# Comparison windows in PSUM, a staggered projection, a repacked edge pass and earlier loads in a four-layer graph network

## The diff under test

- `window`, the second operand of the comparisons, is read from PSUM and no longer from SBUF, in all passes. In `gat_pass` the weights (`factors`) that scale the gathered rows are written to PSUM by ScalarE and read there.
- `Project`'s second normalisation and product of a chunk run beside the first normalisation of the next chunk, with buffers of their own.
- Pass 5 is a function of its own, `edge_pass`: the one-hot is the stationary operand and messages and edge features, side by side, are the moving one (256 columns); the sums are copied to SBUF and transposed back; messages have two buffers.
- In `gat_pass` the transposed one-hots come from a comparison of edge columns, loaded by a broadcasting DMA, with each partition's lane, and no longer from transposes and copies. The own scores are kept in DRAM. 
- Loads between passes come earlier or in two parts (4 chunks, then 21): the input features during `prepare`; `XT` in `normalise`; `HT` in `gat_output` and `gin_output`. First gathers wait for the index alone, not for cleared regions.
- In `aggregate` the partial sums of a half share one bank.

```diff
                              .rearrange("(p f) -> p f", p=whole)).then_inc(sem, 16)
                 sp.dma_start(to[whole:whole + 1, 0:left], net.dram[name][whole * GPH * GE:E]
                              .rearrange("(p f) -> p f", p=1)).then_inc(sem, 16)
+            for k in range(5):
+                sp.dma_start(net.C[0:SUB, k * 20 * D:(k + 1) * 20 * D].rearrange("p (t f) -> p t f", f=D),
+                             net.dram["x"][k * 2500:(k + 1) * 2500, :]
+                             .rearrange("(t p) f -> p t f", p=SUB)).then_inc(features, 16)
             sp.wait_ge(step, 4)
             sp.dma_start(net.DST[P:P + EP].rearrange("(p f) -> p f", p=GP), dst_f).then_inc(told, 16)
...
-                for k in range(5):
-                    sp.dma_start(Cc[0:SUB, k * 20 * D:(k + 1) * 20 * D].rearrange("p (t f) -> p t f", f=D),
-                                 net.dram["x"][k * 2500:(k + 1) * 2500, :]
-                                 .rearrange("(t p) f -> p t f", p=SUB)).then_inc(s["loaded"], 16)
-            else:
-                sp.dma_start(A[:, 0:N], net.XT).then_inc(s["loaded"], 16)
+            if not first:
+                sp.dma_start(A[:, 0:LEAD * CH], net.XT[:, 0:LEAD * CH]).then_inc(s["loaded"], 16)
+                sp.dma_start(A[:, LEAD * CH:N], net.XT[:, LEAD * CH:N]).then_inc(s["rest"], 16)
             with sp.Fori(0, NCH) as c:
                 sp.wait_ge(s["x_ready"], c + 3)
                 sp.sem_inc(s["carried"], 1)
...
             def add_x(c, k):
+                if isinstance(c, int) and c == LEAD:
+                    dve.wait_ge(s["rest"], 16)
                 nc.vector.tensor_tensor(net.col(A, c), net.col(A, c), net.col(B, c),
                                         ALU.add).then_inc(s["x_ready"], 1)
...
-    NB = 2 * GPH
-    bank_of = lambda h, q, k: net.psum[0:high[k], (h * SG + q) % NB * 512 + k * W:(h * SG + q) % NB * 512 + (k + 1) * W]
+    bank_of = lambda h, q, k: net.psum[0:high[k], h * 512 + (k * SG + q) * W:h * 512 + (k * SG + q + 1) * W]
+    window = net.psum[:, 2 * 512:2 * 512 + W]
...
+                def compare(i, h):
+                    dve.wait_ge(summed[h], (r * NIT + i) * SG + SG)
+                    nc.vector.tensor_tensor(
+                        onehot[:, h * ST:(h + 1) * ST, :],
+                        net.rel_n[:, bass.ds(i * 2 * HALF + h * ST, ST)].unsqueeze(2)
+                        .broadcast_to([P, ST, W]),
+                        window.unsqueeze(1).broadcast_to([P, ST, W]),
+                        ALU.is_equal).then_inc(onehot_ready[h], 1)
...
+def edge_pass(net, table):
+    nc = net.nc
+    A, B, Cc, V = net.A, net.B, net.C, net.nc.vector
+    WIDE = HALF * D
+    rows = [net.work[:, h * HALF * XW:h * HALF * XW + WIDE] for h in range(2)]
+    attr = [B[:, (2 + h) * WIDE:(3 + h) * WIDE] for h in range(2)]
+    msgs = [[B[:, (4 * k + h) * WIDE:(4 * k + h + 1) * WIDE] for h in range(2)] for k in range(2)]
+    both = [[B[:, (2 * k + h) * WIDE:(2 * k + h + 3) * WIDE].rearrange("p (k r) -> p k r", k=3)[:, ::2, :]
+             for h in range(2)] for k in range(2)]
+    onehot = [net.onehot[:, h, :, :] for h in range(2)]
+    staged = [net.wtmp[0:W, h * 512:(h + 1) * 512] for h in range(2)]
+    bank = lambda k: net.psum[:, k * 512:(k + 1) * 512]
+    window = bank(4)[:, 0:W]
...
+                def gather(i, n, k):
+                    pool.wait_ge(index_ready, r * (NIT + 1) + i + 1)
+                    for h in range(2):
+                        pool.wait_ge(message[h], n + 1)
+                        pool.sem_inc(moved, 1)
+                        for t in range(HALF):
+                            pool.indirect_dma_start(
+                                rows[h][:, t * D:(t + 1) * D], None, table,
+                                bass.IndirectOffsetOnAxis(ap=net.index[:, k, h * HALF + t:h * HALF + t + 1], axis=0)
+                            ).then_inc(gathered[h], 16)
+                each(pool, r, gather)
...
+        @block.scalar
+        def _(act):
+            S = nc.scalar
+            for h in range(2):
+                act.sem_inc(copied[h], 1)
+            R = act.value_load(net.rounds[0:1, 0:1], min_val=1, max_val=256)
+            with act.Fori(0, R) as r:
+                act.wait_ge(cleared, r + 1)
+                def turn(i, n, k):
+                    for h in range(2):
+                        act.wait_ge(message[h], n + 2)
+                        S.activation(msgs[k][h], msgs[k][h], ACT.Relu).then_inc(relued[h], 1)
+                        act.wait_ge(packed[h], n + 2)
+                        act.wait_ge(turned[h], n + 1)
+                        S.copy(staged[h], bank(h)[0:W, :]).then_inc(copied[h], 1)
+                each(act, r, turn)
         @block.tensor
         def _(pe):
+            T = nc.tensor
+            for h in range(2):
+                pe.sem_inc(packed[h], 1)
+                pe.sem_inc(turned[h], 1)
             R = pe.value_load(net.rounds[0:1, 0:1], min_val=1, max_val=256)
             with pe.Fori(0, R) as r:
...
+                def add(i, n, k, h):
+                    _, at = nc.values_load_multi_w_load_instructions(
+                        net.base_now[0:1, bass.ds(i * 2 * GPH + h * GPH, GPH)], engines=(mybir.EngineType.DVE,),
+                        min_val=0, max_val=N,
+                        skip_runtime_bounds_check_because="base_now is kept at N or below where it is written")
+                    dve.wait_ge(turned[h], n + 2)
+                    dve.wait_ge(added[1 - h], n + (2 if h else 1))
+                    for q in range(GPH):
+                        if q:
+                            dve.wait_ge(sums, n * 6 + h * 3 + 2)
+                        for a in range(2):
+                            region = A if a == k else Cc
+                            done = added[h] if (q, a) == (GPH - 1, 1) else sums
+                            V.tensor_tensor(region[:, bass.ds(at[q], W)], region[:, bass.ds(at[q], W)],
+                                            bank(2 + h)[:, (2 * q + a) * W:(2 * q + a + 1) * W], ALU.add
+                                            ).then_inc(done, 1)
+                def turn(i, n, k):
+                    first = isinstance(i, int)
+                    stage_index(net, i + 1 if first else dve.snap(i + 1), 1 - k).then_inc(index_ready, 1)
+                    for h in range(2):
+                        dve.wait_ge(gathered[h], n * 256 + 256)
                         dve.wait_ge(attr_loaded[h], n * 32 + 32)
...
+    def centre_second(self, dve, n):
+        net = self.net
+        dve.wait_ge(self.mean2, n + 1)
+        net.nc.vector.tensor_tensor(self.c2, self.h_now, dense(net, 1), ALU.subtract).then_inc(self.centred2, 1)
+    def scale_second(self, dve, n):
+        V = self.net.nc.vector
+        dve.wait_ge(self.dev2, n + 1)
+        V.reciprocal(self.a2, self.a2).then_inc(self.inverse2, 1)
+        dve.wait_ge(self.inverse2, n + 1)
+        V.tensor_tensor(self.a2, self.c2, self.a2, ALU.mult).then_inc(self.scaled, 1)
     def vector(self, dve, c):
         net = self.net
         V, A, B, Cc = net.nc.vector, net.col(net.A, c), net.col(net.B, c), net.col(net.C, c)
         V.tensor_tensor(A, A, Cc, ALU.mult).then_inc(self.average, 1)
+        self.centre_second(dve, c)
         dve.wait_ge(self.y, c + 1)
         dve.wait_ge(self.x_loaded, c * 16 + 16)
         V.tensor_tensor(B, B, Cc, ALU.add).then_inc(self.x, 1)
+        self.scale_second(dve, c)
         dve.wait_ge(self.mean1, c + 1)
-        V.tensor_tensor(Cc, B, dense(net, 1), ALU.subtract).then_inc(self.centred1, 1)
+        V.tensor_tensor(Cc, B, dense(net, 0), ALU.subtract).then_inc(self.centred1, 1)
         dve.wait_ge(self.dev1, c + 1)
-        dve.wait_ge(self.x_saved, c * 16 + 16)
         dve.sem_inc(self.carried, 1)
         V.reciprocal(A, A).then_inc(self.inverse1, 1)
         dve.wait_ge(self.inverse1, c + 1)
-        V.scalar_tensor_tensor(out=B, in0=Cc, scalar=0.0, in1=A, op0=ALU.max, op1=ALU.mult).then_inc(self.h, 1)
-        dve.wait_ge(self.mean2, c + 1)
-        V.tensor_tensor(Cc, B, dense(net, 1), ALU.subtract).then_inc(self.centred2, 1)
-        dve.wait_ge(self.dev2, c + 1)
-        dve.sem_inc(self.carried, 1)
-        V.reciprocal(A, A).then_inc(self.inverse2, 1)
-        dve.wait_ge(self.inverse2, c + 1)
-        V.tensor_tensor(A, Cc, A, ALU.mult).then_inc(self.scaled, 1)
+        dve.wait_ge(self.h_saved, c * 16 + 1)
+        V.scalar_tensor_tensor(out=self.h_now, in0=Cc, scalar=0.0, in1=A, op0=ALU.max, op1=ALU.mult
+                               ).then_inc(self.h, 1)
...
+    factors, window = bank(2)[:, 0:P], bank(3)[:, 0:W4]
...
-                pool.wait_ge(cleared, r + 1)
...
+                    sp.sem_inc(moved, 1)
+                    half = j * 2 if isinstance(j, int) else sp.snap(j * 2)
+                    for a in range(2):
+                        sp.dma_start(flipped[a * W4:(a + 1) * W4, :].rearrange("p (h f) -> p h f", h=2),
```

(125 more changed lines are left out.)

495 lines of the change are left out of this document (289 added, 206 removed).

## The computation

```python
h = relu(layernorm(x)); x = x + sage(h)      # three rounds of the line below
#   agg = segment_sum(x[src], dst); x = relu(concat([x, agg * inv_count]) @ W + b)
h = relu(layernorm(x)); x = x + gat(h)       # attention over edges and a self loop, 4 heads
#   alpha = softmax over dst of leaky_relu(a_src[src] + a_dst[dst]); out = segment_sum(xh[src] * alpha)
#   h2 = out + b + h; return h2 + gelu(layernorm(h2) @ w1 + b1) @ w2 + b2
h = relu(layernorm(x)); x = x + gin(h)
#   aggr = segment_sum(relu(h[src] + edge_attr), dst); two linear layers with batch norms
h = relu(layernorm(x)); x = x + (h + segment_sum(h[src] + edge_attr, dst))
```

## The kernel as it stood

| | before |
|---|---|
| measured time, median of 3 | 15633.81 us |
| the profiled execution: its time, its span | 15599.52 us, 15597.7 us |
| busy: PE, PEld, DVE, ACT, POOL | 43%, 37%, 22%, 7%, 60% |
| granted TensorE clock, mean | 0.549 of full speed |
| gathers: passes 1 to 3 and 6 (L761), pass 4 (L1276), pass 5 (L761) | 6272, 1568, 1568 |
| gathers in a stretch of 400 us: pass 2 (3200 to 3600 us), pass 3 (5600 to 6000 us) | 279, 266 |
| the same, pass 4 (8800 to 9200 us), pass 5 (11600 to 12000 us) | 234, 259 |
| the same, in stretches with a change of stage: 4800, 7200, 10400, 12800, 13200 us | 246, 187, 203, 105, 220 |
| transpose of the attention one-hots (L1403), ACT copy behind it (L1336) | 784 matmuls, 196 of 585 ns |

### One profiled run, no edit

How to read it: one execution, slowest core, us unless ns; L and a number is a source line. 1 busy time by engine, 2 the same in 40 slices (tenths; PEclk the granted TensorE clock), 3 DMA queues, 4 the chain that set the end, 5 groups by cost and what they waited for, 6 DMA issues and landing times. The chain is left out here.

```text
span 15597.7 us, 109679 instructions
## 1 busy us (share of the span) xinstructions
PE 6744.5 (43%) x30570; PEld 5729.6 (37%) x30571; DVE 3360.8 (22%) x6077; ACT 1059.9 (7%) x2079; POOL 9435.3 (60%) x9490
## 2 busy tenths in 40 slices
PE   3334333333333444443444444575565556333333
PEld 2333333333332223232333333435565554333233
DVE  4222222000001111121333333342111114111111
ACT  1000000000000000000111111140000002000000
POOL 1666666666666666665555555306666661566666
PEclk8555555555555555555555556575555557555555
DMA  3111111111111222222111111122232222222222
GB/s 91 47 48 48 47 49 44 49 48 48 48 49 48 57 57 59 56 61 50 42 44 44 43 44 45 45 87 84 82 90 84 85 80 81 68 54 53 54 55 52
DMA packets 502638, 904.96 MB, mean 58 GB/s; under 512 B 171985, under 2 KB 324470, under 8 KB 500896
## 3 DMA queue, kind: packets, MB, share of 16 engines
q0 software_dynamic: 301056, 623.59, 16.2%
q1 hardware_dynamic: 201412, 279.27, 5.5%
HBM read 795.34 MB, written 106.87 MB: 58 GB/s over the span
## 5 line engine op out<-in xcount | busy, mean ns | idle before, releaser
L761 POOL DMA_INDIRECT work<-rows_a,index x4704 | 4653.6, 989 | 2284.7 <-issue 1532.4
L823 PE MATMUL psum<-onehot,work 128*128 128x80 f32 x12544 | 2707.6, 412 | 4482.0 <-DMA work<-rows_a,index 3114.8
L823 PEld LDWEIGHTS psum<-onehot,work 128*128 128x128 f32 x12544 | 2617.3, 320 | 4587.4 <-issue 4577.2
L761 POOL DMA_INDIRECT work<-rows_b,index x3136 | 3174.3, 1012 | 1593.4 <-issue 1065.0
L1276 POOL DMA_INDIRECT regionC<-attention_rows,index x1568 | 1561.3, 996 | 1198.0 <-PE psum L1373 642.9
L905 DVE TENSOR_TENSOR regionA<-regionA,psum 128x80 f32 x980 | 230.2, 235 | 5278.7 <-remote 3467.0
L823 PE MATMUL psum<-onehot,regionB 128*128 128x80 f32 x3136 | 749.8, 411 | 634.4 <-issue 451.3
L823 PEld LDWEIGHTS psum<-onehot,regionB 128*128 128x128 f32 x3136 | 715.9, 327 | 658.8 <-issue 650.5
L834 PE MATMUL psum<-onehot,regionB 128*128 128x80 f32 x3136 | 744.4, 412 | 441.3 <-issue 441.0
L834 PEld LDWEIGHTS psum<-onehot,regionB 128*128 128x128 f32 x3136 | 715.4, 328 | 452.1 <-issue 451.8
L871 DVE TENSOR_TENSOR onehot<-rel_n,window 128x1280 f32<-128x1280 f32 x490 | 730.7, 1492 | 175.7 <-issue 171.0
(11 more groups left out here) (327 smaller groups left out, 6414.4 us busy)
## 6 DMA issues: line engine op xcount, KB each, us to landing
regionB<-in_edge_attr SPq DMA_DIRECT2D x195, 512.0 KB
work<-rows_a,index POOLq DMA_INDIRECT x4704
work<-rows_b,index POOLq DMA_INDIRECT x3136
regionC<-attention_rows,index POOLq DMA_INDIRECT x1568
x_transposed<-regionA SPq DMA_DIRECT2D x75, 250.0 KB, 6.2
rows_a<-regionC SPq DMA_DIRECT2D x50, 250.0 KB
h_transposed<-regionB SPq DMA_DIRECT2D x50, 250.0 KB, 5.2
regionB<-h_transposed SPq DMA_DIRECT2D x2, 6250.0 KB, 25.4
```

The costliest lines, as they stand in the source:

```text
L761: pool.indirect_dma_start(rows3[h][:, t, :], None, table, bass.IndirectOffsetOnAxis(ap=net.index[:, k, h * ST + t:h * ST + t + 1], axis=0) ...
L823: last = nc.tensor.matmul(bank_of(h, q, 0), msgs3[h][:, t, 0:D], onehot[:, h * ST + t, :], start=(k == 0), stop=(k == GT - 1))
```

## Forecast, written ahead of the run

GpSimd's gathers, one after the other, were taken to bound the edge passes. Savings of 240 us (plain passes), 245 (pass 4), 150 (pass 5) and 200 (between passes) made 835 us, to about 14800 us, range 14450 to 15150.

## Timing with the edit

The edit saved 1.6% of the run time.

The changed kernel takes 15385.93 us (median of 8 runs, 15375.09 to 15411.23), the kernel before on the same chip 15634.96 us (8 runs, 15602.82 to 15667.36): a ratio of 0.9844 (95% interval 0.9832 to 0.9855), 249 us less where 835 were forecast.

The account below looks back on a forecast made before the run.

Parts of the forecast that it names:

- the first one: Passes over the edges: bound by GpSimd's gathers one after the other, 0.94 us each, the next starting 0.30 us later.
- The gathers themselves: Plain passes: VectorE instructions with two SBUF operands hold GpSimd; a window in PSUM frees it, mean gather 989 ns against 940.
- The step from cheaper gathers to a shorter pass: Four plain passes: cheaper gathers shorten each of 49 iterations by about 1.2 us, about 240 us over the four.
- the staggered normalisations: Projection beside pass 3: staggering matters only after the pass's last chunks, some 30 us of the 200 us between passes.
- Pass 4, the attention: Sixteen transposes and four copies leave the chain, a load and one comparison come in: 5 us an iteration, 245 us.
- Pass 5: 150 us forecast: Pass 5: one matmul stream and double message buffers bring it near the plain pass, 3 us an iteration, 150 us.
- Between passes: Gathers start before regions are cleared, six large loads hidden or split: 20 to 40 us at seven places, 200 us.
- The strongest way to a slower kernel: Passes 4 and 5: edge-column load and 256-column matmuls cost 6 us more an iteration, 15780 us; chance of slower 0.04.

## Afterwards

### Why the prediction was wrong

**Outcome and main cause.** 15385.93 us came instead of 14800, 249 us gained instead of 835 (ratio 0.9844, 0.9832 to 0.9855). The direction was right and the size off by more than three. The step that failed is the first one, that the passes are bound by GpSimd's gathers one after the other, so that cheaper gathers shorten a pass. The runs of gathers end in waits for TensorE's sums, and these sums come late while gathers stream: with the gathers of all passes 346 us cheaper, the long waits between them grew by 234 us. The test of the step: with the windows and the attention weights put back in SBUF, and all else as changed, the kernel took 15449.4 us, ratio 0.9815 (0.9788 to 0.9841) against 0.9889 (0.9872 to 0.9905) for the changed kernel on the same chip. The four plain passes were 49 us longer for it, the passes over the attention edges and with edge features 192 us shorter. So the operands in PSUM gained nothing as a whole; what the change gained came from its other parts.

That gathers held up from outside can go with a shorter pass is shown by one more run: with the operands left in PSUM and each comparison of passes 4 and 5 made twice, the first time with a window in SBUF, VectorE had some 250 us of needless work more, and the kernel took 15041.72 us, ratio 0.9624 (0.9608 to 0.964) against 0.9844 and 0.9889 for the changed kernel in two comparisons. The pass over the attention edges fell to 2352.2 us from 2656.8 and 2759.7. Whether it is the hold-up of the gathers that brings TensorE's results earlier, or the later start of VectorE's further work, no run parted.

**The gathers themselves: right.** The prediction said that an instruction of VectorE with two SBUF operands holds GpSimd and that a window in PSUM frees it, 240 us over the four plain passes. The mean gather of the larger group went from 989 to 948 ns, and the gathers of the four plain passes together from 6204.4 to 5943.7 us, 261 less. The Trainium skill says so too (SBUF — State Buffer, "Who interferes with whom"): a VectorE instruction with two SBUF inputs contends with a GpSimd instruction that reads SBUF. The trace agrees: 1.73 us for a gather under such a comparison, 0.94 without.

**The step from cheaper gathers to a shorter pass: wrong, 240 us forecast, 91 came.** Passes 1, 2, 3 and 6 got 23.5, 5.0, 56.6 and 5.8 us shorter, while the waits of passes 1, 2 and 6 grew by 55 to 65 us each. The prediction took the busy time of the bound engine for the path, and in these passes never asked what ended its idle time. The page of the profile before showed that time: 2284.7 us idle before the gathers of `rows_a`, of which 1532.4 were the 0.3 us between gathers; the other 750 were waits for something else. Four row buffers in pass 6 instead of two did not remove them (2255.0 us against 2262.1 with two on the same chip, the long waits 304 us against 309): GpSimd often ran 48 gathers in a row instead of 32 and then waited the longer, 8.7 us in one iteration instead of about 6. With the operands back in SBUF the four passes took 49 us more, so of the 91 us no more than some 49 are the windows'.

**Pass 3's 57 us.** This is the pass in which the projection runs along, and in the kernel before its waits were 60 to 75 us longer than those of passes 1, 2 and 6; after the change they are level (317.5 against 297 to 317): here alone the cheaper gathers (54 us) were not eaten by longer waits. That fits the staggered normalisations, which the prediction gave some 30 us; no run took the staggering alone, so it stays argued.

**Pass 4, the attention: 245 us forecast, 11 came.** The step that failed: that sixteen transposes and four copies leave a chain that GpSimd waits for, 5 us an iteration. They left it, but the chain's time was for the most part that of TensorE's late results: the second sum of 32 matmuls came a median of 3.6 us after its last matmul's start before the change and 10.4 us after it. With the load of the edge columns and the comparison that replaced the transposes left out as well, so with still less to do, the pass took 310 us more (3069.9 against 2759.7 us on one chip). In it no gather was held up, and a sum that TensorE had issued came out 38 us later, behind the last gather of the run. With SBUF operands it came after 0.45 us, and the pass took 2637.3 us, 122 less than the changed kernel on that chip. That is still only 30 us under the 2667.7 us of the kernel before, on another chip, so the part of the forecast that was to come from the transposes was too large even without the operands in PSUM.

**Pass 5: 150 us forecast, 23 came.** Gathers 34 us cheaper, long waits 10 longer. With its window in SBUF the pass took 2372.0 us instead of 2438.3 on one chip, and with the comparison made twice 2371.0. So moving the window to PSUM took back some 66 us of what the new pipeline gave. With its window in SBUF the pass is 57 us shorter than the 2428.7 us of the kernel before, though on another chip; that is the nearest that the runs come to the pipeline's own share, against 150 forecast.

**Between passes: 200 us forecast, 94 came.** The term was 20 to 40 us at each of seven places; four of them did not move by more than about 4 us, the other three gave 22, 29 and 48. The estimate per place roughly held, the count of places did not.

**The strongest way to a slower kernel** was that the 1 MB load of edge columns and the wider matmuls cost 6 us an iteration in passes 4 and 5. It did not come about: both passes got shorter, and without the load pass 4 was longer. The wider matmuls were not run alone.

**What stays open.** Why TensorE's results are late while gathers stream, and whether a hold-up of the gathers is what brings them earlier. In passes 5 and 6 of the changed kernel it isn't the loading of instructions (at most two loads in either pass, none in their middle), and in pass 4 the loads are as many in the fast kernels as in the slow ones (64 in the changed kernel, 65 with the doubled comparison, 64 without the edge columns). Nor is it the clock: the granted clock is 0.50 and 0.51 in the windows of passes 1 and 6 before and after, and 0.55 to 0.58 in three windows of pass 4 of the six changed kernels compared there. A held gather alone is not enough: one was held for 1.4 to 1.9 us in each iteration of pass 4 of the changed kernel, and the sum issued around it still came 6 us or more later, a median of 20 us on one chip and 10 on the other. Nor does an unbroken stream slow TensorE at once: with four row buffers it made 35 matmuls in 7.75 us amid undisturbed gathers before it fell to one in 2 to 3 us. A clear by GpSimd itself of 3.45 us, 49 times 3.45 = 169 us in all, was given back by about half; five register reads at a time gave nothing, but they also came with 109 instead of 64 instruction loads. With SBUF operands and with the doubled comparison as many gathers of pass 4 were held (111 and 113), yet the pass took 2637.3 and 2352.2 us, on two chips: the hold-ups came mostly at the 1st to 5th gather of a run in the first and at the 5th to 8th in the second. That the later one serves more of the chain fits the median lag of the 32 matmuls with 16 columns, about 30 us in the first and 8 in the second, but no run moved the hold-up alone.

### What to carry to other kernels

Before counting an engine's cheaper instructions as time, read what ends its idle stretches and whether these would take the gain back; a stretch in which the next engine starts at the same moment as the bound one names the common releaser. Where GpSimd issues gathers without a break and waits for TensorE, compare the start of a sum's last matmul with the start of its consumer: when it is tens of microseconds, the sums are what GpSimd waits for, and cheaper gathers will not help. It is then worth trying on the chip what a brief hold-up of the gathers early in each run does: here a doubled comparison of 2.3 us in pass 4 and of twice 1.5 us in pass 5 gave more than the whole change, while a clear and short register reads by GpSimd only cost time. And put back each part of a change by itself: the part that the forecast was surest of gained nothing here.

### What the runs showed that was not expected

- TensorE's results come 0.2 to 0.5 us after the last matmul's start in a pause of the gathers, and up to 38 us (median of a pass) in an undisturbed run of 32 gathers. In a run of 47 undisturbed gathers its matmuls came 35 in 7.75 us at first and then one in 2 to 3 us, with nothing in the profile to wait for. The Trainium skill (SBUF — State Buffer, "SBUF: two separate sides") says that TensorE never waits on anyone for a port and that a DMA and a compute operation can't slow each other. These traces don't show that the port or the transfer is what delays TensorE, but they do show a delay that goes with the stream of gathers.
- Less work can cost time: leaving out 98 loads of 512 KB and 49 comparisons made the pass 11% longer (3069.9 against 2759.7 us), and adding 149 comparisons made the kernel 2.2 to 2.7% faster by its ratio to the kernel before.
- The same pass of the same kernel took 2656.8 us on one chip and 2759.7 on another, and up to 2805.8 there in kernels that differ from it in another pass alone, while the plain passes of the same kernel were within 0.8%; the median lag of the sum was 10.4 us in the first and 19.9 in the second.
